# Sequences and experts written out straight, rings numbered through, and a small PSUM piece emptied ahead of a step's two blocks

### Which function is being tuned?

```python
def reference(x, ...):                       # x: 16 x 1024 token ids
    h = table[x] + bias                      # 16 x 1024 x 256, table is L0_tok_weight.T
    a = layernorm(h)
    qkv = a @ w_qkv.T + b_qkv                # 16 heads of 16
    attn = softmax(q k^T * 16 ** -0.5)       # full 1024 x 1024 rows
    h = h + (attn v) @ w_out.T + b_out
    z = layernorm(h)                         # 16384 tokens
    probs = sigmoid(z @ gate_w.T); top_vals, sel = top_k(probs, 2)     # 16 experts
    # rank of each choice within its expert; only those below capacity (2560) are kept
    padded[sel * capacity + rank] = z
    y = gelu(padded @ w1) @ w2               # 256 -> 512 -> 256, each expert
    h = h + sum over the two choices of y[slot] * weight
```

### What does the change do?

It does three things. The loops over windows and over pairs of experts are written out, so every wait is on a constant and the `begun` semaphore goes. The rings of `s1_ps` and `s2_ps` are numbered through over all blocks, modulo 3; before, a group of 64 blocks had the fixed order 0, 1, 2, ... with its last block in bank 1, so that this block and the second of the next group came only two blocks after the last user of their bank. And on ScalarE and VectorE the emptying of a small piece, now a function `empty_small`, stands ahead of the two blocks of the step in place of behind them; on VectorE also ahead of statistics and routing of that step. The order on TensorE stays.

```diff
-RING = tuple(i % 3 for i in range(SC - 1)) + (1,)
+RING = 3
...
-def wait(eng, sem, value, begun=None):
-    if not is_int(value) or value > 0:
-        if begun is not None and not is_int(value):
-            value = eng.to_reg(value)
-            eng.wait_ge(begun, 1)
+def wait(eng, sem, value):
+    if value > 0:
         eng.wait_ge(sem, value)
...
-        def windows(eng, window, unrolled=1):
-            full = (True, True, True)
-            flags = lambda w: (w >= 1, 0 <= w < NB, w + 1 < NB)
-            window(-1, flags(-1))
-            for w in range(unrolled):
-                window(w, flags(w))
-            with eng.Fori(unrolled, NB - 1) as w:
-                window(w, full)
-            window(NB - 1, flags(NB - 1))
-            window(NB, flags(NB))
+        def windows(window):
+            for w in range(-1, NB + 1):
+                window(w, (w >= 1, 0 <= w < NB, w + 1 < NB))
...
             @block.scalar
             def _(act):
+                def empty_small(t, w, flags):
+                    work = small_work(t - 1)
+                    if work is None or not here(flags, work[1]):
+                        return
+                    name, lu, part = work
+                    u, b, gb = w * G + lu, w + lu // G, lu % G
...
+                    if name == "qk":
+                        if part % 2 == 0:
+                            return
+                        half = part // 2
+                        cols = slice(512 * half, 512 * half + 512)
+                        act.wait_ge(qk_s, u * 2 + half + 1)
+                        wait(act, split_s, (u - 1) * 2 + half + 1)
+                        act.activation(qk_full[:, cols], m_ps[:, :], ACT.Identity, bias=b_qk[:, gb:gb + 1]).then_inc(qk_fulls, 1)
...
                 def window(w, flags):
...
+                        empty_small(t, w, flags)
                         if cur:
...
                             for i in range(2):
                                 act.wait_ge(s2_s, (w * WIN + t) * 2 + i + 1)
-                                act.activation(probs[(t // 2) % 2][:, 2 * hp + i, :], s2_ps[:, RING[2 * o + i], :], ACT.Exp,
+                                act.activation(probs[(t // 2) % 2][:, 2 * hp + i, :], s2_ps[:, ((w * WIN + t) * 2 + i) % RING, :], ACT.Exp,
                                                scale=HD ** -0.5).then_inc(exp_s, 1)
-                        work = small_work(t - 1)
-                        if work is None or not here(flags, work[1]):
-                            continue
-                        name, lu, part = work
...
             @block.vector
...
                         lu, step = ahead // STEPS, ahead % STEPS
+                        empty_small(t, w, flags)
                         if here(flags, lu):
...
-                                dve.tensor_reduce(half_max[:, at, step % 2:step % 2 + 1], s1_ps[:, RING[2 * step + i], :], AX.X, ALU.max).then_inc(s1_max, 1)
+                                dve.tensor_reduce(half_max[:, at, step % 2:step % 2 + 1], s1_ps[:, (u * SC + step * 2 + i) % RING, :], AX.X, ALU.max).then_inc(s1_max, 1)
...
             @block.tensor
...
-                            wait(pe, s1_max, (w + 3) * (G * SC) + ((lu - 3 * G) * SC + bank_user_before(2 * step + i) + 1))
-                            pe.matmul(s1_ps[:, RING[2 * step + i], :], q_stack[gb][at:at + KQ, pair * N + n * P:pair * N + n * P + P],
+                            block = u * SC + 2 * step + i
+                            wait(pe, s1_max, block - RING + 1)
+                            pe.matmul(s1_ps[:, block % RING, :], q_stack[gb][at:at + KQ, pair * N + n * P:pair * N + n * P + P],
...
-                            wait(pe, exp_s, (w * G + g) * SC + bank_user_before(2 * o + r) + 1)
-                            pe.matmul(s2_ps[:, RING[2 * o + r], :], k_stack[g][at:at + KS, hp * N + mt * P:hp * N + mt * P + P],
+                            block = (w * WIN + t) * 2 + r
+                            wait(pe, exp_s, block - RING + 1)
+                            pe.matmul(s2_ps[:, block % RING, :], k_stack[g][at:at + KS, hp * N + mt * P:hp * N + mt * P + P],
...
-        def pairs(eng, body):
-            body(0, True, False)
-            with eng.Fori(1, PAIRS - 1) as j:
-                body(j, False, False)
-            body(PAIRS - 1, False, True)
+        def pairs(body):
+            for j in range(PAIRS):
+                body(j, j == 0, j == PAIRS - 1)
```

More of the change, by code:

```diff
@@ L98, in small_work, with attention_and_routing @@
     return SMALL.get(t)
[L101 to L107, removed]
-def wait(eng, sem, value, begun=None):
-    if not is_int(value) or value > 0:
-        if begun is not None and not is_int(value):
-            value = eng.to_reg(value)
-            eng.wait_ge(begun, 1)
+def wait(eng, sem, value):
+    if value > 0:
         eng.wait_ge(sem, value)
-def attention_and_routing(nc, begun, dram, NB, CAP):
+def attention_and_routing(nc, dram, NB, CAP):
     SLOTS = E_ * CAP
@@ L310, in window @@
                         if t == 0 and nxt:
-                            wait(sp, emb_in, (w + 1) * 16 * NT, begun)
+                            wait(sp, emb_in, (w + 1) * 16 * NT)
                             sp.dma_start(tok[:, :], dram["tok"][w + 1]).then_inc(tok_in, 16)
-                        if is_int(w) and 0 <= w < 2:
+                        if 0 <= w < 2:
                             at = w * WIN + t
@@ L324, in window @@
                             u, gb, b = w * G + g + 2, (g + 2) % G, w + (g + 2) // G
-                            if is_int(w) and w < 0:
+                            if w < 0:
                                 sp.wait_ge(ones_s, PAIR * G)
-                            wait(sp, split_s, u * 2 + 2, begun)
-                            wait(sp, s2_s, (u - G + 1) * SC, begun)
+                            wait(sp, split_s, u * 2 + 2)
+                            wait(sp, s2_s, (u - G + 1) * SC)
                             for n in range(3):
@@ L336, in window @@
                         if o == MAX_AT + 1 and here(flags, g + 1):
-                            wait(sp, max_rows_s, w * G + g + 2, begun)
+                            wait(sp, max_rows_s, w * G + g + 2)
                             for r in range(PAIR):
@@ L341, in window @@
                         if t == OUT_AT[-1] + 2 and prv:
-                            wait(sp, h2_s, w * NT, begun)
+                            wait(sp, h2_s, w * NT)
                             sp.dma_start(dram["out"][w - 1], h2[:, :, :]).then_inc(h2_st, 16)
-                windows(sp, window, 2)
-                wait(sp, h2_st, 16 * NB, begun)
+                windows(window)
+                wait(sp, h2_st, 16 * NB)
             @block.gpsimd
             def _(pool):
-                pool.memset(begun_mark[:, :], 0.0).then_inc(begun, 1)
                 pool.memset(ident[:, :], 0.0).then_inc(consts, 1)
@@ L384, in layer_norm @@
                         return
-                    wait(pool, rstd_done, b + 1, begun)
+                    wait(pool, rstd_done, b + 1)
                     for n in range(NT):
@@ L397, in window @@
                             cols = slice(512 * half, 512 * half + 512)
-                            wait(pool, qk_fulls, u * 2 + half + 1, begun)
-                            wait(pool, qk_out, u * 2 + half + 1, begun)
+                            wait(pool, qk_fulls, u * 2 + half + 1)
+                            wait(pool, qk_out, u * 2 + half + 1)
                             pool.tensor_tensor(qk_part[1][:, cols], qk_full[:, cols], qk_part[0][:, cols].bitcast(F32), ALU.subtract).then_inc(split_s, 1)
@@ L403, in window @@
                             if n == 0:
-                                wait(pool, tok_in, (w + 1) * 16 + 16, begun)
-                                wait(pool, base_s, w + 1, begun)
+                                wait(pool, tok_in, (w + 1) * 16 + 16)
+                                wait(pool, base_s, w + 1)
                             pool.indirect_dma_start(emb[:, n, :], None, dram["table"],
@@ L408, in window @@
                         if t == EMB_AT and nxt and cur:
-                            wait(pool, emb_in, (w + 2) * 16 * NT, begun)
+                            wait(pool, emb_in, (w + 2) * 16 * NT)
                             pool.tensor_tensor(emb[:, :, :], emb[:, :, :], b_tok[:, :].unsqueeze(1).broadcast_to((P, NT, C)),
@@ L412, in window @@
                         if t == HOLD_AT and cur:
-                            wait(pool, h2_st, w * 16, begun)
-                            wait(pool, xn2_s, w * NT, begun)
-                            wait(pool, base_s, w + 1, begun)
+                            wait(pool, h2_st, w * 16)
+                            wait(pool, xn2_s, w * NT)
+                            wait(pool, base_s, w + 1)
                             pool.tensor_copy(h2[:, :, :], base[:, :, :]).then_inc(held_s, 1)
                         if t == BASE_AT and nxt:
```

(108 more changed lines are left out.)

35 lines of the change are left out of this document (7 added, 28 removed).

### What did one profiled run look like?

One profiled execution on the slowest core, in us unless ns is written; L12 is line 12 of the kernel. 1 busy time (PEld: TensorE's weight loads), 2 busy tenths in 40 slices (PEclk: granted clock), 3 DMA queues, 4 the chain that ended last, 5 costly groups with the idle time before them and its releaser, 6 DMA issues. The chain is left out here.

```text
span 4783.7 us, 92664 instructions
## 1 busy us (share of the span) xinstructions
PE 4425.6 (93%) x26836; PEld 2267.2 (47%) x26836; DVE 3475.9 (73%) x6763; ACT 2976.9 (62%) x5602; POOL 1598.5 (33%) x1209
## 2 busy tenths in 40 slices
PE   5999999999999999999999999999998599999998
PEld 2333333333333333333333333333333499999997
DVE  5888888888888887878887888888882355555553
ACT  0677676777777776767776777777775144444443
POOL 2212323232323223232323231323202255555555
PEclk7999999999999999999999999999996699999999
DMA  2777323222322222233222222322220255555554
GB/s 47 169 159 153 55 37 55 37 46 37 48 40 38 38 37 40 39 49 44 38 37 38 37 38 37 46 41 38 37 28 10 55 104 106 103 106 105 104 106 67
DMA packets 224126, 293.07 MB, mean 61 GB/s; under 512 B 36880, under 2 KB 189200, under 8 KB 223632
## 3 DMA queue, kind: packets, MB, share of 16 engines
q1 hardware_dynamic: 159120, 222.84, 25.6%
q0 software_dynamic: 64512, 64.16, 9.7%
HBM read 77.22 MB, written 135.33 MB: 44 GB/s over the span
## 5 line engine op out<-in xcount | busy, mean ns | idle before, releaser
L618 DVE TENSOR_REDUCE half_max<-s_ps 128x1 f32<-128x512 f32 x4096 | 2611.3, 684 | 634.8 <-PE s_ps L779 621.3
L470 ACT ACTIVATE probs<-s_ps 128x512 f32<-128x512 f32 x4096 | 2217.7, 598 | 997.3 <-PE s_ps L785 971.5
L779 PE MATMUL s_ps<-k_stack,q_stack 48*128 48x512 f32 x4096 | 1569.3, 463 | 76.6 <-DVE half_max L618 63.7
L785 PE MATMUL s_ps<-q_stack,k_stack 50*128 50x512 f32 x4096 | 1571.4, 461 | 40.7 <-issue 36.3
L785 PEld LDWEIGHTS s_ps<-q_stack,k_stack 50*128 50x128 f32 x4096 | 649.2, 189 | 1271.1 <-ACT probs L470 1093.0
L806 PE MATMUL o_ps<-probs,v_sb 128*32 128x512 f32 x8192 | 1125.1, 622 | 0.0
L779 PEld LDWEIGHTS s_ps<-k_stack,q_stack 48*128 48x128 f32 x4096 | 637.4, 190 | 191.0 <-DVE half_max L618 175.7
L904 POOL DMA_INDIRECT out_rows<-y,token_of x320 | 531.8, 1662 | 462.5 <-DVE y L984 238.8
L400 POOL TENSOR_TENSOR qk_part<-qk_full,qk_part 128x512 fp32r<-128x512 f32 x128 | 163.0, 1274 | 1565.3 <-ACT qk_part L487 1565.3
L949 ACT ACTIVATE hid_full<-hid_ps 128x512 f32<-128x512 f32 x320 | 191.6, 599 | 542.8 <-PE hid_ps L1024 542.8
L1036 PE MATMUL y_ps<-w,hid 128*128 128x256 f32 x3840 | 479.5, 285 | 0.0
(11 more groups left out here) (106 smaller groups left out, 3000.0 us busy)
## 6 DMA issues: line engine op xcount, KB each, us to landing
q_stack<-qk_part SPq DMA_DIRECT2D x384, 128.0 KB, 6.1
k_stack<-qk_part SPq DMA_DIRECT2D x384, 128.0 KB, 6.5
slot_rows<-empty SPq DMA_DIRECT2D x80, 516.0 KB, 8.9
rows<-slot_rows SPq DMA_DIRECT2D x80, 516.0 KB, 4.3
out_rows<-h SPq DMA_DIRECT2D x16, 1024.0 KB, 8.7
w_raw<-in_w SPq DMA_DIRECT2D x32, 512.0 KB, 6.3
out_rows<-y,token_of POOLq DMA_INDIRECT x320, 3.9
slot_rows<-xn,slot_at POOLq DMA_INDIRECT x256
```

Of the source, the lines that this page charges most:

```text
L470: act.activation(probs[(t // 2) % 2][:, 2 * hp + i, :], s2_ps[:, RING[2 * o + i], :], ACT.Exp, scale=HD ** -0.5).then_inc(exp_s, 1)
L618: dve.tensor_reduce(half_max[:, at, step % 2:step % 2 + 1], s1_ps[:, RING[2 * step + i], :], AX.X, ALU.max).then_inc(s1_max, 1)
L779: pe.matmul(s1_ps[:, RING[2 * step + i], :], q_stack[gb][at:at + KQ, pair * N + n * P:pair * N + n * P + P], k_stack[gb][at:at + KQ, cols: ...
L785: pe.matmul(s2_ps[:, RING[2 * o + r], :], k_stack[g][at:at + KS, hp * N + mt * P:hp * N + mt * P + P], q_stack[g][at:at + KS, cols:cols + ...
```

### How long did it take before?

| what | before |
|---|---|
| time, median of 3 runs | 4778.97 us (4776.32 to 4788.12) |
| the profiled execution's own time; its span | 4785.39 us; 4783.7 us |
| busy over the span: TensorE, VectorE, ScalarE, GpSimd | 93%, 73%, 62%, 33% |
| instructions in the span | 92664 |
| bytes on the instruction queues (q8, q14) | 4.05 MB, 2.02 MB |
| busy in 1500 to 2000 us (first stage): TensorE, VectorE, ScalarE | 469.81, 413.20, 358.14 us of 500 |
| granted TensorE clock, same stretch | 0.98 |
| busy in 3800 to 4200 us (experts): TensorE | 398.96 us of 400 |
| step of the first stage, from 4096 blocks of each kind between 124.8 and 3691.8 us | 1.74 us |

### Did it help?

The edit saved 4.1% of the run time.

The changed kernel takes 4582.85 us (median of 4 runs, 4578.74 to 4585.35) against 4777.65 us for the kernel before, measured beside it. The ratio is 0.9587, 95% interval 0.957 to 0.9603: 195 us, or 4.1%, faster. The prediction was 4620 us, range 4565 to 4730 us.

The account below looks back on a forecast made before the run. The prediction took TensorE to bound both stages, with only idle time of the first stage to win. Its terms summed as 4779 - 36 - 40 - 85 = 4618 us, stated as 4620 us, range 4565 to 4730 us.

Parts of the forecast that it names:

- only idle time of TensorE could be won there: First stage: TensorE is busy 470 of 500 us in its middle, so only its idle time can be won.
- The loops: Loop over 14 windows: TensorE's 13 "issue" waits at jumps back, 36.3 us, should all go when written out.
- Numbering the ring through: Scores for the maximum: 63.7 us of waits for VectorE's reductions, some 128 from early bank reuses; about 40 us saved.
- The early emptying: Shared bank of small pieces: about 125 us of TensorE's waits estimated; emptying two blocks earlier should save say 85 us.
- The feared starving of the rings: First stage: late blocks cost TensorE 0.7 us per projection half, 0.2 per other piece; 224 us, about 4840 us; slower: chance 0.05.
- Three banks and 0.48 us of idle a step on ScalarE: Exp steps: emptying a projection half costs 1.4 us, TensorE needs the Exp only 1.74 us on; few new waits expected.
- The experts: Expert stage: TensorE is busy 399 of 400 us, so no idle time can be won there.

### Why was the prediction right, and where its sum was not?

The direction and the range were right: 195 us were won where 159 had been forecast (4583 us against 4620), all of it in the first stage. That only idle time of TensorE could be won there was not: of the 202.5 us by which the profiled span fell 136 were idle and 66 busy time. Of its three terms one was 61 us too low, one (40 us) brought nothing that could be measured, and one held, some 12 us too low. That the sum came within 37 us is in part luck: the first two misses have opposite signs.

- **The main cause of the result is twofold, half and half.** With the loops written out alone the kernel took 4686.7 us against 4783.9 before (97 us less); with the early emptying alone it took 4687.0 us (97 us less). Together they gave 195 us. They add up, because one takes away time mostly at 13 window borders (67 of its 95 us in the trace) and the other at the pieces inside the windows.
- **The loops were priced at 36 us and brought 97.** The prediction took the idle time that the list of waits put down to "issue", 13 times 2.8 us, as the whole price of a jump back. It was the smaller part. In the looped kernel the granted clock of TensorE fell to half at each of the 13 jumps, and the two steps behind it took 75.0 us over the 13 places in place of 44.0, which is 31 us more; all of that counts as busy time. Another 15 us lay in the last window, straight code in both, where the clock was at half for 68 us in the looped and for 24 us in the straight kernel; why it came back later in the looped one is open. The last 13 us are a balance over the inside of the windows: 21 us less, most of it by 0.07 to 0.2 us a step, many of them steps where TensorE waits for another engine, and 8 us more at the gate's products, where the clock falls in both kernels. The register operations between instructions of VectorE and ScalarE are a likely reason for the 21 us, but this was not tried. The step of the prediction that failed: a stall of TensorE was costed by its length alone, and its busy time was taken as fixed.
- **That a standstill can bring the clock down was tested without a jump.** In the straight kernel TensorE was made to wait for a small load at the same 13 places. It stood 0.7 to 1.3 us longer there, the clock fell at 5 of the 13, and at those five the next two steps were 1.5 to 2.8 us longer; the kernel took 4708.3 us in place of 4686.7. What else a jump might do to the clock beside standing was not taken apart, and a standstill as long as the jump's 2.8 us was not tried without one. Nor is a standstill the only thing behind which the clock falls: in the straight kernel it fell in each of the windows 1 to 14 at a run of 32 matmuls of 16 columns (the gate's), with TensorE busy without a gap in the 10 us before.
- **The Trainium skill, page "TensorE: Matmul & The Clock Gate", section "What's actually happening", says that "the default state is throttled, and activity releases the throttle".** The traces agree as far as 0.53 was granted behind a short standstill and 1.00 in most of the dense work; but what the profile calls busy does not hold the clock by itself, for behind those narrow matmuls it was 0.54 over 7.5 us, all of them busy.
- **Numbering the ring through was priced at 40 us and brought none.** With the loops written out, the kernel took 4686.7 us with the old ring and 4695.7 with the new one; with the early emptying too, 4593.7 and 4582.9. The intervals of the ratios overlap in both pairs; in the first all four times with the new ring are above all four with the old one. The prediction counted early reuses of a bank (128) and gave each its share of the wait. With the loops written out, 63 of these waits went (191 to 128), but only 5 of 65 us with them: TensorE then met VectorE's work a step later, at the piece of normalised outputs, and stood 21 us longer there. The reading that fits is that VectorE was behind by its whole queue and not by the block that reused a bank early, and that a bank's order gives no time when the engine that empties it is late anyway.
- **The early emptying was priced at 85 us of about 125 waited for, and brought 96 to 109 in straight code (by the ratios), 97 in looped.** The waits for an emptying of the shared bank shrank from 138 to 19 us. ScalarE's share was about 50 us: with its emptying alone put back the kernel took 4631.0 us. The term held, a little low.
- **The feared starving of the rings came to little.** The prediction's strongest case against itself was that late Exp and reductions would cost 0.2 to 0.7 us for each piece, 224 us in all. TensorE's wait for `probs` was 5.4 us in the whole changed kernel (4.3 before), and that for the reductions rose by 20 us. By the early emptying alone, in straight code, it rose by 12 us with the old ring (65.4 to 77.5) and by 24 with the new one (60.5 to 84.0). Three banks and 0.48 us of idle a step on ScalarE were slack enough for the Exp, as the prediction had reckoned; VectorE's reductions came a little late.
- **The experts did not change,** as forecast: from the first stage's last product of probabilities by values to the end of the span 1088.0 us before and 1087.6 after.

### What carries over to other kernels?

Cost a stall of TensorE by the granted clock behind it as well as by its length: compare the length of the same matmuls just after the stall and elsewhere, because the loss stands under "busy". A loop whose body keeps TensorE dense may lose more at its jump back than the idle row shows; here 5.2 us a jump, of which 2.8 were idle. Look for the same loss behind runs of very narrow matmuls, where no idle row stands at all. When a buffer is shared by many small pieces, let the engine that empties it do so before its regular work of the step, if that work has a ring with slack; but look for the engine that is behind before changing the order of a ring.

### What did the runs show of the hardware?

- The branch records of the looped kernel's trace show a jump back of the window loop on TensorE taking 3.4 to 4.2 us, all 13 times, and 0.22 us for the five jumps of the shorter expert loop; on VectorE and ScalarE it took 45 to 74 ns in both. The Trainium skill, page "Advanced Engine Details and Errata", section "Control Flow Timing", gives a compare-and-branch as about 108 ns; that is the order of the other engines, and the measurement differs by a factor of 35 for TensorE's long body. Why it takes so long was not tried, but the trace points at the loading of instructions: in each of the 13 long branch records, and in none of the short ones, the instruction queue q8 starts one transfer of 16 KB, 0.9 to 1.6 us after the branch began; the transfers took 1.0 to 1.9 us, and each time the branch ended 1.3 to 1.5 us after its transfer had.
- Behind a standstill of TensorE of about a microsecond the granted clock halved at 5 of 13 places, and behind the jump with its 2.8 us on average at all 13. It also halved at a run of 32 matmuls of 16 columns with no idle time in the 10 us before them, in each of the windows 1 to 14 of the straight kernel. The same program had the clock at half for a different time in its last window from one execution to another, worth 7 us in one trace.
- With 20840 register operations, moves and branches less, the steps inside the windows of the first stage took 13 of 2986 us less. What of that is theirs was not taken apart from the clock.
